# Attention 0: the causal term moves from TensorE into VectorE's row maxima, and the k copy moves from VectorE to ScalarE

**Trace summary.** How to read it: one execution, slowest core, us unless ns; L and a number is a source line. 1 busy time by engine, 2 the same in 40 slices (tenths; PEclk the granted TensorE clock), 3 DMA queues, 4 the chain that set the end, 5 groups by cost and what they waited for, 6 DMA issues and landing times.

```text
span 1154.8 us, 30809 instructions
## 1 busy us (share of the span) xinstructions
PE 914.0 (79%) x9301; PEld 667.4 (58%) x9301; DVE 754.3 (65%) x2735; ACT 633.5 (55%) x1931; POOL 657.4 (57%) x888
## 2 busy tenths in 40 slices
PE   2648999842993888849758999669588999999868
PEld 2424556522982656538636666569246666666657
DVE  6966787760443899853458678534668777777754
ACT  3744666420551777624326766324266788787743
POOL 3755676466757887364485666454654555555510
PEclk9977999965995899968859999879689999999989
DMA  3082000011231500012135000022100000000001
GB/s 117 21 329 116 2 0 0 2 39 50 78 85 42 193 26 19 2 37 70 52 102 202 7 9 1 29 58 57 39 22 6 10 9 5 9 9 9 1 1 37
DMA packets 50354, 54.90 MB, mean 48 GB/s; under 512 B 7248, under 2 KB 43600, under 8 KB 49232
## 3 DMA queue, kind: packets, MB, share of 16 engines
q1 hardware_dynamic: 42352, 32.68, 8.7%
q10 hardware_dynamic: 3808, 12.63, 3.1%
q0 software_dynamic: 4096, 8.40, 2.5%
HBM read 34.02 MB, written 19.66 MB: 46 GB/s over the span
## 4 chain that ended last, share of the span: by engine, by line
PE 45%; DVE 21%; issue 10%; POOL 9%; ACT 9%; DMA 3%; SPq 2%; POOLq 0%; DVEq 0%; ACTq 0%
PE bank L1513 7%; PE bank L1069 6%; PE bank L1079 4%; ACT shared L1643 4%; PE bank L1532 3%; PE bank L217 3%; POOL rows_in L1398 3%; DVE shared L607 3%; PE bank L276 2%; DVE m L613 2%; PE bank L1541 2%; PE bank L234 1%; PE bank L286 1%; DVE ss L1736 1%; PE bank L255 1%
## 5 line engine op out<-in xcount | busy, mean ns | idle before, releaser
L430 ACT ACTIVATE shared<-bank 128x512 f32<-128x512 f32 x192 | 104.3, 595 | 46.3 <-PE bank L264 43.1
L1411 POOL TENSOR_TENSOR shared<-early,one 128x512 f32<-128x512 f32 x85 | 88.2, 1040 | 68.7 <-PE bank L1069 68.6
L1827 POOL TENSOR_TENSOR shared<-shared,rec 128x512 f32<-128x512 f32 x64 | 78.7, 1246 | 74.0 <-DVE rec L1721 74.0
L1643 ACT ACTIVATE shared<-bank,m 128x128 f32<-128x128 f32 x256 | 91.0, 383 | 50.5 <-DVE m L1716 50.5
L613 DVE TENSOR_REDUCE m<-bank 128x4 f32<-128x512 f32 x128 | 82.1, 683 | 28.0 <-PE bank L234 27.5
L1821 POOL TENSOR_TENSOR early<-early 128x1024 f32<-128x1024 f32 x32 | 60.8, 1901 | 63.9 <-ACT early L1620 63.8
L726 POOL TENSOR_TENSOR ks<-qkv,one 128x384 bf16<-128x384 f32 x96 | 69.4, 723 | 41.9 <-PE bank L208 32.4
L607 DVE CUSTOM_DVE_ANT_0 shared<-bank,amf 128x128 bf16<-128x128 f32 x256 | 56.7, 286 | 33.2 <-issue 33.2
L726 POOL TENSOR_TENSOR qs<-qkv,one 128x384 bf16<-128x384 f32 x96 | 69.1, 719 | 3.8
L276 PE MATMUL bank<-shared,vaug 128*32 128x128 f32 x1536 | 63.5, 283 | 0.3 <-ACT shared L430 0.3
L1355 DVE TENSOR_SCALAR shared<-bank,b1s 128x128 f32<-128x128 f32 x92 | 28.1, 347 | 50.9 <-PE bank L1069 50.9
(11 more groups left out here) (350 smaller groups left out, 2799.4 us busy)
## 6 DMA issues: line engine op xcount, KB each, us to landing
rows_in<-w SPq DMA_DIRECT2D x4, 2048.0 KB, 21.2
rows_in<-shared SPq DMA_DIRECT2D x85, 64.0 KB, 1.6
ctx<-in_ctxT SPq DMA_DIRECT2D x64, 64.0 KB, 1.8
early<-in_w ACTq DMA_DIRECT2D x2, 2048.0 KB, 15.4
w<-in_w ACTq DMA_DIRECT2D x2, 2048.0 KB, 9.5
early<-in_w SPq DMA_DIRECT2D x3, 1024.0 KB, 8.4
early<-rows_in SPq DMA_DIRECT2D x46, 64.0 KB, 1.8
extra<-rows_in SPq DMA_DIRECT2D x39, 64.0 KB, 1.8
```

The lines of the kernel that those rows point to most:

```text
L430: nc.scalar.activation(K.pt[:, u % 2, :], K.pC[u % 2][:, :], ACT.Exp).then_inc(K.exp_done, 1)
L1411: nc.gpsimd.tensor_tensor(K.w1t[:, j % 2, :], F.w1[:, bass.ds(e, 1), :].rearrange("p a n -> p (a n)"), K.one[:, :].to_broadcast([D, 4 * T] ...
L1643: op = nc.scalar.activation(K.pt[:, u % 2, a * T:(a + 1) * T], K.pS[u % 2][:, a * T:(a + 1) * T], ACT.Exp, bias=K.m[:, h:h + 1], accum_out ...
L1827: nc.gpsimd.tensor_tensor(p, p, K.rec[:, 4 * u:4 * u + 4].unsqueeze(2).to_broadcast([T, 4, T]), ALU.mult).then_inc(K.p3_ready.sem, 1)
```

**Starting point.**

- median of 3 runs: 1161.62 us
- profiled execution: 1156.63 us, span 1154.8 us
- TensorE matmuls, share of the span: 914.0 us, 79%
- VectorE: 754.3 us, 65%
- ScalarE: 633.5 us, 55%
- GpSimd: 657.4 us, 57%
- attention 0 in the span: about 90 to 235 us
- mask matmuls of the row scores in attention 0 (L217, causalb): x64, 379 ns each
- VectorE's copy of the transposed k (L599): x16, 692 ns each

**Reference program.**

```python
def attention(x, wq, wk, wv, wo, bo):
    b, t, _ = x.shape
    q = (x @ wq).reshape(b, t, HEADS, HEAD_DIM)
    k = (x @ wk).reshape(b, t, HEADS, HEAD_DIM)
    v = (x @ wv).reshape(b, t, HEADS, HEAD_DIM)
    scores = jnp.einsum('bqhd,bkhd->bhqk', q, k)
    mask = jnp.arange(t)[:, None] < jnp.arange(t)[None, :]
    scores = jnp.where(mask, -jnp.inf, scores)
    attn = jax.nn.softmax(scores / np.sqrt(HEAD_DIM), axis=-1)
    ctx = jnp.einsum('bhqk,bkhd->bqhd', attn, v).reshape(b, t, EMB)
    return ctx @ wo + bo
...
h = layernorm(x, ln1_scale, ln1_shift)
x = x + attention(h, wq, wk, wv, wo, bo)
```

**Change tried.** In attention 0 the row scores no longer begin with a matmul of an identity and the causal mask per bank. VectorE adds the mask itself, in float32 from the constants, in the instruction that takes the maximum; this is the form that attention 2 already uses, with one instruction per head (four per bank) instead of one per bank. The copy of the transposed k to SBUF, in attention 0 VectorE's, becomes ScalarE's, as in the other attentions, right behind its copy of the transposed q. The masks of the transposed scores stay TensorE's.

```diff
@@ row_scores (TensorE)
         wait(pe, K.smax_done, 4 * k + 2 * p)
-        if lay == 0:
-            for b in range(2):
-                mask(K.pS[b], K.causal)
         for a in range(G):
...
-                                      start=(lay != 0 and a == 0), stop=(a == G - 1), skip_group_check=True)
+                                      start=(a == 0), stop=(a == G - 1), skip_group_check=True)
@@ body (ScalarE)
             keep_qT(nx)
-        if lay and nx.exists():
+        if nx.exists():
             keep_kT(nx)
@@ attn_dve (VectorE)
-    def keep_kT(s):
-        wait(dve, K.kt_ready, s.n + k0 + 1)
-        nc.vector.tensor_copy(K.kt[:, s.par, :, :].rearrange("p j q -> p (j q)"), K.pTb[:, 0:8 * T]).then_inc(K.kt_done, 1)
-
     def masked_max(s, u):
...
         out = unit_max(K, u)
+        masks = K.amf[:, 0, :] if lay == 2 else K.consts[:, CONST_AT["causal"]]
         for a in range(G):
-            op = nc.vector.tensor_tensor_reduce(K.masked[:, u, a, :], K.pS[u % 2][:, a * T:(a + 1) * T], K.amf[:, 0, :], 1.0,
+            op = nc.vector.tensor_tensor_reduce(K.masked[:, u, a, :], K.pS[u % 2][:, a * T:(a + 1) * T], masks, 1.0,
                                                 3.0 * NEG, ALU.add, ALU.max, accum_out=out[:, a:a + 1])
@@ body (VectorE)
         if a.exists():
-            (row_max, row_max, masked_max)[lay](a, 0)
-            (row_max, row_max, masked_max)[lay](a, 1)
+            (masked_max, row_max, masked_max)[lay](a, 0)
+            (masked_max, row_max, masked_max)[lay](a, 1)
...
-            (row_max, row_max, masked_max)[lay](a, 2)
-            (row_max, row_max, masked_max)[lay](a, 3)
+            (masked_max, row_max, masked_max)[lay](a, 2)
+            (masked_max, row_max, masked_max)[lay](a, 3)
             split_max(a)
...
-        if lay == 0 and nx.exists():
-            keep_kT(nx)
```

**Forecast.** The prediction took a chain once around each attention 0 step, 9.1 to 9.2 us against 8.08, as the bound: about 13 x 1.0 = 13 us lost, 1 to 2 given back, so 1173 us, range 1165 to 1178.

**Effect.** Change in run time: +1.7%.

The change made the kernel slower: 1179.47 us (median of 4 runs, 1174.58 to 1183.21) against 1160.8 us of before (4 runs). The ratio is 1.0168, with a 95% interval of [1.0133, 1.0203]. The profiled execution of after took 1176.59 us with a span of 1174.8 us, 20.0 us more than the span of before (1154.8).

The account below looks back on a forecast made before the run.

Parts of the forecast that it names:

- a chain that goes once around each step: Attention 0: row scores, VectorE's maxima, variance product, second rstd, q and k copies, next scores; 9.1 to 9.2 us.
- The rival I gave: Attention 0: unseen slack, TensorE stays the limit, keeps 0.3 to 0.5 us in 16 steps; about 1155 us; faster 0.10.
- the length of the chain once around: Attention 0, per step: terms sum to 8.93 us, with hand-offs 9.1 to 9.2 us, against a step of 8.08 us.
- 0.96 for the masked maxima: VectorE, attention 0: 0.22 us each, eight to a pair 1.77 against 1.29 us, twice per step: +0.96 us.
- hand-offs put at 0.1 each: Waits between engines along attention 0's chain, estimated at 0.1 us each, raising 8.93 to 9.1 to 9.2 us.
- 1.0 us by 13: Attention 0: 13 bodies have both second rstd and maxima, each losing 1.0 us, about 13 us lost.
- 1 to 2 us back: Attention 0's first and last bodies, where the chain is open, give 1 to 2 us back.
- VectorE's saved k copy: Attention 0: VectorE gets 0.69 us back from the k copy, but behind the variance product, outside the chain.

**Why the prediction was wrong in its size, and right about the cause.**

**The main cause: a chain that goes once around each step became the limit in place of TensorE.** It runs from the row scores over VectorE's maxima and what stands behind them to the variance product, then over ScalarE's second rstd and its copies of q and k to the next row scores. Slower masked maxima and the k copy both lie on it. The proof is the kernel in which all the work of the change stayed and only the second rstd went behind the two copies: 1157.8 us instead of 1179.47, with ten steps in the middle of attention 0 of 84.4 us instead of 101.65. (The clock stayed at 2.4 GHz there, so this also holds what the clock had cost.) VectorE had the same operations there and did them in 8.4 to 8.5 us per step, so its load was not the limit. The prediction named this chain ahead of TensorE's load, and that was right: TensorE, busy 79.75 of 80 us before, was busy 64.09 after, so the products saved there were worth nothing.

**Direction: right.** I forecast slower; the ratio was 1.0168. The rival I gave, in which TensorE stays the limit and gains, did not occur.

**Time: wrong.** I forecast 1173 us, 1165 to 1178; measured were 1179.47 us. The step that failed was the length of the chain once around, put at 9.1 to 9.2 us. It was 10.17 us on average over ten steps. The sum lacked what GpSimd adds to VectorE's operations when the two overlap, what TensorE's lower clock adds, and a later start of the row scores.

- *The bare length was right.* I summed 5.16 us of VectorE up to the variance product, 0.96 for the masked maxima, 0.43 for the rstd, 1.98 for two copies, 0.40 for the scores, and hand-offs put at 0.1 each. With GpSimd's split of k held back and TensorE's idle time filled with products of no use, a step took 9.03 us, and its VectorE part 6.05 to 6.16. The masked maxima cost 56.7/256 = 0.22 us each, as they did in attention 2.
- *Missing: VectorE's stretch was taken as it stood, as if no other engine could lengthen it.* At 2.4 GHz the part from the first maximum to the end of the variance product took 6.87 us, not 5.16 + 0.96 = 6.12. The last part of the split maxima moved from 4.70 to 5.60 us behind the first maximum, while TensorE's k transposes came forward from 5.07 to 4.76 us behind it. So GpSimd's split of k, which follows those transposes, now ran against the last part of the split maxima (0.80 us instead of 0.19) and against the variance product (0.37 instead of 0.16). With GpSimd's split held back until the variance product was done, steps at 2.4 GHz fell from 9.95 to 9.2 us and the kernel from 1179.47 to 1168.68 us (by 10.8 us, or by 9.3 when each is set against the kernel before that ran beside it). Such an overlap costs only on the chain: with the rstd behind the copies it was still in the trace, and the kernel took 1157.8 us. The Trainium skill, page "SBUF — State Buffer", section "Who interferes with whom", says that a VectorE instruction with two SBUF inputs contends with a GpSimd instruction that reads SBUF, that contention for their shared ports is an exclusive lock, and that the order of issue decides who blocks. The trace agrees: the short VectorE operation, begun 0.08 us behind GpSimd's, ended 0.05 us after it.
- *Missing: TensorE's clock.* I took its products at 2.4 GHz throughout. Idle 1.2 to 1.3 us twice per step, it fell to 1.2 GHz in four stretches beyond 120 us (granted clock 0.83 in 20 us). Three of them fall in the ten steps, and a step with one took 10.6 to 10.7 us instead of 9.95. There the projection took 1.49 us instead of 0.81, VectorE waited 0.56 us for it, and the exponentials, late too, held the rstd back. (GpSimd's split came too late there to lengthen the variance product, which took 0.16 us; even so the step was 0.7 us longer.) With products of no use in the gaps the clock stayed at 2.4 GHz (1.00), no such step was left, and the kernel took 1173.76 us. The Trainium skill, page "TensorE: Matmul & The Clock Gate", section "A second HAM failure mode: psum-queue depth-cycling", tells of another kernel in which short, frequent idle times between groups of products make the clock swing between its two levels. The trace agrees: the clock fell, and no idle time of TensorE in those steps was longer than 1.34 us.
- *Missing: the start of the row scores.* Once TensorE waited for the k copy, the scores began 0.25 us behind its end, not 0.1 as estimated; with the gaps filled they began 0.10 behind it, and a step at 2.4 GHz took 9.80 us instead of 9.95. Why they start later is not shown; in one step of the change they began 0.11 us behind the copy.
- *Counted too high: what the longer chain costs in all.* I multiplied 1.0 us by 13 and gave 1 to 2 us back. One step of 8.08 us stood for all, where ten averaged 8.16, so a bare step lost 0.87 us. In the kernel with the split held and the gaps filled the time from the first q copy of attention 0 to the last was 133.4 us against 127.3, only 6.1 more: the ten middle steps lost 8.6 us, and the steps at both ends gave 2.5 back, as the steps at the start had been long before, too (11.02 and 8.80 us). That kernel took 1164.54 us, about 5 more than the kernel before beside it.

The sum of the ten middle steps closes: 8.6 us for the chain by itself, 7.9 for the overlap with GpSimd and 3.5 for what the filling removes (about 2 for the clock, 1.5 for the late row scores) make 20.0 us, and 101.65 - 81.64 = 20.0. So the forecast of a loss of 11 to 12 us was the result of two errors against each other, and that it came as near as it did was luck: about twice too much for the bare chain, and nothing for what else fell on it.

**That VectorE's saved k copy brings nothing: right, as far as is shown.** It had stood behind the variance product, outside the chain. On ScalarE it stood inside: moved alone, it cost 8.9 us (1168.21 against 1159.32), though there the copies waited for the exponentials and not for the variance product, which had ended 0.30 us earlier; the mask moved alone cost 8.2 us (1167.48). Neither half of the change was good here.

**What to carry to other kernels.**

An engine that is busy 99% of the time can hide a second limit close behind it: before work is taken off it, follow the chain that goes once around a step, over every engine's program order, and see what the moved work adds there. When such a chain grows, ask also which operations now meet that did not meet before, VectorE against GpSimd above all, and whether TensorE will idle enough to lose its clock. A short operation that stands ahead of a long copy in an engine's order (here 0.43 us of rstd ahead of 1.9 us of copies) can bind two loops together; with it behind the copies the kernel took 1157.8 us instead of 1179.47.

**What the runs showed of the hardware.**

- A VectorE operation on 32 columns took 0.80 us instead of 0.19, because a GpSimd operation of 0.83 us had begun 0.08 us ahead of it. A wait added on GpSimd took the overlap away, and the kernel took 1168.68 us instead of 1179.47.
- The masked maxima with one input in PSUM and one in SBUF were not lengthened in the same way: 0.28 to 0.29 us each in the steps shown, with GpSimd at work beside them (162.53 to 164.02 us in the trace of the change).
- TensorE's granted clock fell to 1.2 GHz although no single idle time in those steps was longer than 1.34 us, and it did not fall in each of them, although the steps look alike. With six more products of 512 columns per step, of no use, it stayed at 2.4 GHz, and the kernel took 1173.76 us instead of 1179.47.
- TensorE's row scores began about 0.25 us behind the end of the copy that they waited for in nearly all steps of the change (idle 1.34 us before them), 0.11 us behind it in one step of the same kernel (idle 1.15 us), and 0.10 us behind it in the kernel with the gaps filled (idle 0.47 us). What decides between the two is not shown.
